# A cross-attention and expert feed-forward kernel: heads normalised three steps ahead, first expert tiles from three pairs of heads in banks of their own, and the last pairs' routing placed ahead of the gates

### Which function is being tuned?

```python
def xattn(v, k, bias, x1, x2, num_heads):          # v = layernorm(x), x1 = x2 = ctx
    kv = vr[:, :, :, None, :] * x2r[:, :, None, :, :]
    y = irfft(rfft(kv, n=2*L) * rfft(k, n=2*L)[None, :, None, None, :], n=2*L)[..., :L]
    y = y + kv * skip
    return einsum('bhijl,bhil->bhjl', y, x1r).reshape(B, D, L)

def ffn(x, w_gate, w1, w3, w2):                    # E, TOPK, H, I = 8, 2, 256, 512
    logits = 30.0 * tanh((x @ w_gate) / 30.0)
    probs = softmax(logits)
    weights = probs * (one_hot(top_k(probs, 2)[1], 8).sum(-2))
    for e in range(8):
        h = silu(x @ w1[e]) * (x @ w3[e])
        out = out + h @ w2[e] * weights[:, e:e + 1]

x = x + xattn(layernorm(x), k, fside, ctx, ctx, 8)
x = x + ffn(layernorm(x), w_gate, w1, w3, w2)
```

### What was edited?

The normalised head `xhat` has three buffers in place of two and is made one step earlier; the statistics of heads 2 and 3 are taken by VectorE ahead of the loop. The early tiles are named from the first three pairs (`EARLY_PAIR` 4 to 2) in three short pieces at heads 10, 11 and 12; their first two tiles are loaded at head 14 and transposed at head 15. Early tiles have several banks for their products in place of one each. In the lists behind the loop, the routing of the last two pairs stands ahead of the gates on ScalarE and VectorE, with halves of the early products between it on TensorE; GpSimd sends all six last heads before the first accumulating scatter. The filler rows are issued 5 by SyncE and 3 by ScalarE in place of 4 and 4.

```diff
     EARLY = 4
-    EARLY_PAIR = 4
+    EARLY_PAIR = 2
+    XH, FIRST = 3, 4
+    SP_FILLS = 5
...
-            xhat = sb("xhat", [P, 2, L], scope=mixing)
+            xhat = sb("xhat", [P, XH, L], scope=mixing)
...
+        early_a = [half[0], half[2], gate_ps[:, :], rank_ps[:, :]]
+        early_b = [half[1], half[3], mix_ps[:, :], half[1]]
...
+            def load_tile(s, q):
+                at = sp.value_load(tile_row[0:1, bass.ds(s, 1)], min_val=0, max_val=E * CAP + (SPARE - 1) * P)
+                after(sp, s_meta, s - 1)
+                after(sp, s_xTps, s - 1)
+                sp.dma_start(xin[:, q, :], regions[bass.ds(at, P), :]).then_inc(s_xin[q], 16)
+
             for t in range(H):
+                if t == H - 2:
+                    sp.wait_ge(s_taba, TABLE_A_ROWS)
+                    for h in range(2 * EARLY_PAIR + 2 - SLOTS, 2 * EARLY_PAIR + 2):
+                        scattered(sp, h)
+                    load_tile(0, 0)
+                    load_tile(1, 1)
...
             for s in range(2, EARLY):
                 load_tile(s, s % 2)
-            fill_behind(sp, 0)
+            store_xn(H - 1)
+            fill_behind(sp, 0, SP_FILLS)
             for h in range(H - SLOTS, H):
                 scattered(sp, h)
-            for part in range(2):
-                sp.wait_ge(s_fill[part], len(range(part, E, 2)) * 16)
+            sp.wait_ge(s_fill, E * 16)
+            sp.wait_ge(s_tabl, TABLE_L_STEPS)
             sp.wait_ge(s_fillw, SPARE * 16)
...
+                    if t % 2 == 1 and t + 4 < H:
+                        rstd_of(t + 3, 2)
                     products(t + 1, 1)
-                if t % 2 == 1 and t + 4 < H:
-                    rstd_of(t + 3, 2)
                 if t + 1 < H:
                     skip_in(t + 1)
-                if t >= 5:
+                if 5 <= t < H - 1:
                     send(t - 5)
 
             def add(s, q4, live=None):
@@ -504,15 +509,12 @@
                     in_=ys[q][:, :], in_offset=None, bounds_check=TOKENS - 1, oob_is_err=False,
                     compute_op=ALU.add).then_inc(s_add[q], 16)
 
-            send(H - 5)
             rstd2_of(PAIRS - 1)
-            send(H - 4)
-            send(H - 3)
+            for h in range(H - 6, H):
+                send(h)
             for h in range(H - 4, H):
                 pool.wait_ge(s_xst[h % 4], (h // 4 + 1) * 16)
             add(0, 0)
-            send(H - 2)
-            send(H - 1)
             steps(pool, add, [0], TILES, 1, 4)
 
...
+                if h < FIRST:
                     act.wait_ge(s_first, 2 * (h + 1))
                 act.wait_ge(s_rstd1, h + 1)
                 act.activation(nmr1[:, h % 2, :], nm1[:, a, :], ACT.Copy, scale=rstd1[:, a:a + 1]).then_inc(s_nmr1, 1)
                 act.wait_ge(s_nmr1, h + 1)
-                after(act, s_vcps, h - 1)
-                after(act, s_u, h - 1)
-                act.activation(xhat[:, h % 2, :], xr[:, h % RING, :], ACT.Identity, bias=nmr1[:, h % 2, :],
+                after(act, s_vcps, h - XH + 1)
+                after(act, s_u, h - XH + 1)
+                act.activation(xhat[:, h % XH, :], xr[:, h % RING, :], ACT.Identity, bias=nmr1[:, h % 2, :],
...
-                if t % 2 == 0 and is_pair((t - 4) // 2):
-                    take_xT2((t - 4) // 2)
-                if t + 2 < H:
-                    normalise(t + 2)
-                if t % 2 == 1 and is_pair((t - 3) // 2):
-                    make_rows((t - 3) // 2)
-                if t + 2 < H:
-                    take_vc(t + 2)
-                if t % 2 == 1 and is_pair((t - 5) // 2):
-                    weigh((t - 5) // 2)
-                if t + 4 < H:
-                    stats(t + 4)
-                if t + 1 < H:
-                    skip_matrix(t + 1)
-                if t % 2 == 0 and is_pair((t - 4) // 2):
-                    soften((t - 4) // 2)
-                if t % 2 == 0 and is_pair((t - 2) // 2):
-                    var2((t - 2) // 2)
+                if t % 2 == 0:
+                    if is_pair((t - 4) // 2):
+                        take_xT2((t - 4) // 2)
+                    if t + 3 < H:
+                        normalise(t + 3)
+                    if t + 2 < H:
+                        take_vc(t + 2)
+                    if t + 4 < H:
+                        stats(t + 4)
+                    if t + 1 < H:
+                        skip_matrix(t + 1)
+                    if is_pair((t - 4) // 2):
+                        soften((t - 4) // 2)
+                    if is_pair((t - 2) // 2):
+                        var2((t - 2) // 2)
+                else:
+                    if t + 4 < H:
+                        stats(t + 4)
+                    if t + 2 < H:
+                        take_vc(t + 2)
+                    if is_pair((t - 5) // 2):
+                        weigh((t - 5) // 2)
+                    if is_pair((t - 3) // 2):
+                        make_rows((t - 3) // 2)
+                        copy_rows((t - 3) // 2)
+                    if t + 1 < H:
+                        skip_matrix(t + 1)
+                    if t + 3 < H:
+                        normalise(t + 3)
 
...
 
+            def take_first_xT():
+
+                act.wait_ge(s_xTps, 2)
+                act.activation(xTe[:, :, :, :].rearrange("p q m t -> p (q m t)"), xT_bank[:, :], ACT.Copy).then_inc(s_xT, 2)
+
...
                 if not (isinstance(n, int) and n < 2):
                     loads(act, s_add, n - 2, q)
-                y = half[3] if isinstance(n, int) and n < EARLY else y_bank[q]
+                y = early_b[n] if isinstance(n, int) and n < EARLY else y_bank[q]
                 act.activation(ys[q][:, :], y[:, 0:L], ACT.Copy, scale=wt[:, q4, :]).then_inc(s_ys, 1)
 
 
+            take_first_xT()
             take_xT2(PAIRS - 2)
-            take_xT(0, 0)
             soften(PAIRS - 2)
+            var2(PAIRS - 1)
+            make_rows(PAIRS - 1)
+            weigh(PAIRS - 2)
+            copy_rows(PAIRS - 1)
+            take_xT2(PAIRS - 1)
+            take_xT(2, 0)
+            soften(PAIRS - 1)
             gate(0, 0)
-            var2(PAIRS - 1)
-            weigh(PAIRS - 2)
-            make_rows(PAIRS - 1)
-            take_xT(1, 1)
-            take_xT2(PAIRS - 1)
-            weigh_y(0, 0)
-            soften(PAIRS - 1)
+            weigh(PAIRS - 1)
             gate(1, 1)
-            take_xT(2, 0)
-            weigh(PAIRS - 1)
+            gate(2, 0)
+            take_xT(3, 1)
+            fill_behind(act, SP_FILLS, E)
             act.wait_ge(s_mixps, H)
             act.wait_ge(s_base, H)
             act.wait_ge(s_z, H * LB)
+            gate(3, 1)
+            weigh_y(0, 0)
             high_chunks(act, 0)
-            fill_behind(act, 1)
-            gate(2, 0)
-            take_xT(3, 1)
             weigh_y(1, 1)
             high_chunks(act, 1)
-            gate(3, 1)
             weigh_y(2, 2)
             high_chunks(act, 2)
             take_xT(4, 0)
...
                 return link
 
-            def table_early(link):
+            def table_full(link):
+
+                link(dve.tensor_scalar(full_s[:, :], cnt_a[:, :], P.bit_length() - 1, None, ALU.logical_shift_right))
+                link(dve.tensor_tensor_scan(upto[:, :], one_row[:, :], full_s[:, :], 0.0, ALU.mult, ALU.add))
+                link(dve.tensor_scalar(left[:, :], full_s[:, :], -float(P), float(CAP), ALU.mult, ALU.add))
+
+            def table_past(link):
 
                 K = EARLY
                 pst, psn = past[:, 0:K, :], past_n[:, 0:K, :]
-                link(dve.tensor_copy(full_i[:, :], cnt_a[:, :]))
-                link(dve.tensor_scalar(full_s[:, :], full_i[:, :], P.bit_length() - 1, None, ALU.logical_shift_right))
-                link(dve.tensor_copy(full[:, :], full_s[:, :]))
-                link(dve.tensor_tensor_scan(upto[:, :], one_row[:, :], full[:, :], 0.0, ALU.mult, ALU.add))
                 link(dve.tensor_tensor(pst, tile_f[:, 0:K].unsqueeze(2).to_broadcast([1, K, E]),
                                        upto[:, :].unsqueeze(1).to_broadcast([1, K, E]), ALU.is_ge))
-                link(dve.tensor_tensor(psn, pst, full[:, :].unsqueeze(1).to_broadcast([1, K, E]), ALU.mult))
-                link(dve.tensor_reduce(eid[:, 0:K], pst, AX.X, ALU.add))
+                link(dve.tensor_tensor(psn, pst, left[:, :].unsqueeze(1).to_broadcast([1, K, E]), ALU.mult))
                 link(dve.tensor_reduce(first[:, 0:K], psn, AX.X, ALU.add))
+
+            def table_early(link):
+
+                K = EARLY
+                link(dve.scalar_tensor_tensor(tile_row[:, 0:K], first[:, 0:K], -float(P), tile_after[:, 0:K],
+                                              ALU.add, ALU.add))
+                link(dve.tensor_reduce(eid[:, 0:K], past[:, 0:K, :], AX.X, ALU.add))
                 link(dve.tensor_scalar(tile_expert[:, 0:K], eid[:, 0:K], float(E - 1), None, ALU.min))
```

(235 more changed lines are left out.)

62 lines of the change are left out of this document (8 added, 54 removed).

### What did one profiled run look like?

How to read it: one execution, slowest core, us unless ns; L and a number is a source line. 1 busy time by engine, 2 the same in 40 slices (tenths; PEclk the granted TensorE clock), 3 DMA queues, 4 the chain that set the end, 5 groups by cost and what they waited for, 6 DMA issues and landing times.

```text
span 385.3 us, 6395 instructions
## 1 busy us (share of the span) xinstructions
PE 338.0 (88%) x1463; PEld 237.3 (62%) x1464; DVE 214.6 (56%) x517; ACT 149.1 (39%) x398; POOL 176.1 (46%) x157
## 2 busy tenths in 40 slices
PE   1888999799988929678699999999999999999990
PEld 0443655455544415345478888888888888888870
DVE  3479899969989972225667753333333333333320
ACT  3563765647544213363266422222222222222210
POOL 5555968898989722424113322233333222333331
PEclk9999999989999975689999999999999999999996
DMA  4799976667742121216222233333223332322100
GB/s 135 209 263 351 298 235 223 196 207 216 241 164 68 56 65 41 88 33 165 38 55 32 52 55 57 52 53 53 41 41 53 54 55 45 55 40 40 23 2 0
DMA packets 37896, 39.99 MB, mean 104 GB/s; under 512 B 5360, under 2 KB 32752, under 8 KB 37872
## 3 DMA queue, kind: packets, MB, share of 16 engines
q1 hardware_dynamic: 30144, 30.75, 26.7%
q0 software_dynamic: 7152, 8.43, 13.2%
q10 hardware_dynamic: 576, 0.53, 0.5%
HBM read 26.14 MB, written 16.56 MB: 111 GB/s over the span
## 4 chain that ended last, share of the span: by engine, by line
PE 55%; DVE 6%; issue 5%; ACT 2%; POOL 2%; DMA 1%; POOLq 1%; SPq 0%; DVEq 0%; ACTq 0%
PE conv_ps L1129 25%; PE rank_ps L1171 8%; PE gate_ps L1171 8%; PE mix_ps L1161 4%; PE conv_ps L1109 4%; PE conv_ps L1171 2%; PE vc_ps L1097 2%; DVE z L743 2%; POOL kv L443 1%; PE conv_ps L1023 1%; PE gate_ps L1049 1%; ACT W13h L292 1%; DMA out_dram<-ys,idx 1%; DVE W13l L297 1%; DVE gT L942 1%
## 5 line engine op out<-in xcount | busy, mean ns | idle before, releaser
L502 POOL DMA_INDIRECT out_dram<-ys,idx x39 | 60.7, 1558 | 148.8 <-ACT ys L664 141.2
L1023 PE MATMUL conv_ps<-kv,toep 128*128 128x512 f32 x192 | 91.3, 621 | 0.8 <-ACT bias_pp L614 0.8
L942 DVE COPY gT<-mix_ps 128x512 f32<-128x512 f32 x35 | 24.2, 692 | 92.3 <-PE mix_ps L1161 92.3
L1129 PE MATMUL conv_ps<-W13h,xTh 128*128 (+1 forms) x140 | 64.1, 458 | 0.0
L443 POOL TENSOR_TENSOR kv<-vcT 128x1024 f32<-128x1024 f32 x30 | 57.9, 1953 | 6.5 <-ACT vcT L549 5.6
L1023 PEld LDWEIGHTS conv_ps<-kv,toep 128*128 128x128 f32 x192 | 36.2, 198 | 38.6 <-issue 37.4
L1129 PE MATMUL conv_ps<-W13h,xTl 128*128 (+1 forms) x140 | 55.4, 396 | 0.0
L1129 PE MATMUL conv_ps<-W13l,xTh 128*128 (+1 forms) x140 | 55.3, 395 | 0.0
L743 DVE TENSOR_TENSOR z<-conv_ps,vcT 128x1024 f32<-128x1024 f32 x32 | 38.9, 1217 | 10.7 <-PE conv_ps L1023 10.5
L466 POOL DMA_INDIRECT regions<-rows,dest x32 | 31.8, 992 | 23.5 <-DVE dest L816 16.1
L749 DVE TENSOR_REDUCE mixT<-z 128x128 f32<-128x1024 f32 x32 | 39.0, 1220 | 1.1
(11 more groups left out here) (155 smaller groups left out, 453.1 us busy)
## 6 DMA issues: line engine op xcount, KB each, us to landing
W<-in_L_ffn_w_dram SPq DMA_DIRECT2D x24, 512.0 KB, 5.9
xin<-regions SPq DMA_DIRECT2D x39, 129.0 KB, 2.5
xr<-in_x_dram SPq DMA_DIRECT2D x16, 128.0 KB, 3.2
cr<-in_ctx_dram SPq DMA_DIRECT2D x16, 128.0 KB, 3.5
kpad<-in_L_xattn_k_dram SPq DMA_DIRECT2D x16, 128.0 KB, 3.3
toep<-kpad SPq DMA_DIRECT2D x16, 128.0 KB, 2.8
out_dram<-xn SPq DMA_DIRECT2D x16, 128.0 KB, 3.0
regions<-filler SPq DMA_DIRECT2D x11, 129.0 KB, 3.1
```

The lines of the kernel that those rows point to most:

```text
L502: pool.indirect_dma_start(out=out_rows, out_offset=bass.IndirectOffsetOnAxis(ap=idx[q4][:, :], axis=0), in_=ys[q][:, :], in_offset=None, b ...
L942: dve.tensor_copy(gT[:, q].rearrange("p m t -> p (m t)"), g).then_inc(s_gT, 1)
L1023: mm = pe.matmul(conv_ps[m][:, c * 512:(c + 1) * 512], toep[:, h % 3, (m - n) * P:(m - n + 1) * P], kv[:, h % 2, n].rearrange("p b j i -> ...
L1129: mm = pe.matmul(bank, x_part[:, r, m, :], w_part, start=(m == 0 and w_part is high and x_part is xTh), stop=(m == LB - 1 and x_part is xTl))
```

### How fast was the old version?

| what | value |
|---|---|
| median of 3 runs | 387.32 us (386.42 to 388.08) |
| profiled execution | time 387.02 us, span 385.3 us |
| TensorE busy | 338.0 us, 88% |
| VectorE busy | 214.6 us, 56% |
| GpSimd busy | 176.1 us, 46% |
| ScalarE busy | 149.1 us, 39% |
| mean granted TensorE clock | 0.951 of full speed |

### What was expected?

VectorE was taken to pace the heads, the change acting mainly on the passage to the expert tiles: 18 us there plus 3 us in the loop, 387.3 - 21 = 366 us, range 359 to 375 us.

### What happened to the run time?

Run time went down by 6.7%.

The changed kernel takes 360.84 us (median of 4 runs, 360.45 to 362.37) against 386.87 us before: a ratio of 0.933 (0.929 to 0.937), 26 us less. The profiled execution of the changed kernel took 362.37 us, with a span of 360.6 us and a mean granted clock of 0.987.

A forecast was written before the change was run, and what follows sets the result against it.

The forecast's parts named there:

- 3 us from the loop: Attention loop: VectorE nearly full, paces the heads; TensorE's 7.2 us of waits largely slack; removing them counted as only 3 us.
- 18 us from the passage: From last convolution to first steady expert product: 38 us against 56, so 18 us less.
- The 6.1 us of waiting for the first tile's rows go: Behind the last convolution: rows loaded and transposed inside the loop, so TensorE's 6.1 us wait goes.
- Early products run at half clock behind that wait: After the first-tile wait, granted clock 0.50: four early products take 3.77 us instead of 1.96 us.
- The last pair is chosen near 149 us: Routing behind the loop: last pair's choice estimated near 149 us instead of 167.8 us, with separate banks.
- The work left for TensorE is 31 us: Passage: twelve groups of about 2 us plus some 7 us of transposes and routing, 31 us.
- 7 us for waits, scatters and half-clock work: Passage: 7 us added for waits for gates, last scatters and weight chunks, and some half-clock work; 38 us in all.
- the border that the prediction used: End of TensorE's last convolution, near 136.7 us, from which the passage of 55.8 us was counted.
- The strongest way to end slower: Loop and fifth tile: reordered programs starve each head's products by half a microsecond, scatters delay the tile; about 390 us; slower 0.03.

### Why the time fell, and where the prediction was right and wrong

The kernel takes 360.8 us in place of 386.9. The prediction was 366 us: 3 us from the loop and 18 us from the passage between the loop over heads and the steady expert tiles. The total came out near because two terms missed in opposite directions, as said below.

**The main cause is the passage: the order of the engines' lists behind the loop, which mixed the last pairs' routing and the early tiles so that each waited for the other, and the late rows of the first tile.** With the first tiles loaded behind the loop again, but the new lists and banks kept, the kernel took 368.0 us, and with the loop part alone (a third buffer for the normalised head and its earlier normalisation) 382.6 us, so the new lists, banks and the shorter table are worth 14.6 us by themselves. Separate banks with the old lists changed nothing (377.6 us against 377.4), so it is the new order, with these banks, that pays. The banks are what lets TensorE compute three tiles ahead of their gates; a new order without them was not tried. Early first tiles alone, in the kernel before, gave 9.2 us, and on top of the new lists 7.2 us.

How the passage divides, in us, at the moment when VectorE starts to choose the last pair's experts:

| kernel | last sum of the loop to last choice | last choice to first steady product | sum |
|---|---|---|---|
| before | 24.9 | 24.7 | 49.5 |
| early first tiles, old lists | 11.3 | 24.0 | 35.3 |
| new lists and banks, late first tiles | 15.1 | 19.8 | 34.9 |
| changed | 7.9 | 19.9 | 27.7 |

The choice comes sooner by either part of the change; the stretch behind it shrinks only with the new lists. Measured from the last sum, each part gives some 14 us alone and 7 us on top of the other, so they remove in part the same waits.

The mechanism is seen in the kernel before, TensorE's list behind the loop:

```profile
157.50 3.77 PE L1109 MATMUL conv_ps<-W,xTe 128*128 x4 [3.29 <-ACT xTe L645]
...
161.92 1.06 PE L1041 MATMUL gate_ps<-ident,rows 128*128 128x128 f32 x4
```

The last pair's rows were ready at 155.8 us, but their transposes (L1041) stood behind an early product that waited 3.3 us for its tile and then ran at the low clock, and started at 161.9. In the changed kernel they start as soon as the rows are there:

```profile
142.49 1.08 ACT L578 ACTIVATE rows<-xn,nmr,rstd 128x256 f32<-128x256 f32 x2
...
143.94 0.60 PE L1080 MATMUL gate_ps<-ident,rows 128*128 128x128 f32 x4
```

ScalarE's order has a cost of its own. In the kernel before, the softmax of the last pair stands between two gates, and ScalarE loads a function table anew each time it goes from one to the other, three times behind the loop at 1.28 us. Here are the second and the third, the copy of the third early tile that stands behind them, and TensorE's wait for it:

```profile
166.25 1.28 ACT L595 ACT_TABLE_LOAD   x1
167.78 1.28 ACT L655 ACT_TABLE_LOAD   x1
169.56 0.38 ACT L645 ACTIVATE xTe<-vc_ps 128x256 f32<-128x256 f32 x1
170.73 3.45 PE L1109 MATMUL conv_ps<-W,xTe 128*128 x4 [1.48 <-ACT xTe L645]
```

With both softmaxes ahead of the gates there is one such load, at 146.90 us. What these loads are worth by themselves was not tried. Nor were GpSimd's new order and the new split of the filler rows; but in the kernel before, the fifth tile is transposed at 185.76 us without a wait for its rows, so late scatters did not hold the steady tiles there.

Point by point:

- *The 6.1 us of waiting for the first tile's rows go.* Right; no such wait is left.
- *Early products run at half clock behind that wait, and the full clock comes back.* Right: four products take 1.88 us in place of 3.77, and the granted clock from 140 to 150 us is 1.00 in place of 0.50. From the end of the last convolution to the first steady product TensorE is busy 27.5 us in place of 38.3 and idle 2.8 us in place of 17.9. The Trainium skill, TensorE: Matmul & The Clock Gate, section "HAM oscillation — how this bites in real kernels", describes a wait for a transfer behind which the next products run cold; the trace of the kernel before agrees, with 3.77 us for four products behind the wait of 6.1 us. But the clock alone is worth little: with six products that nobody reads in the wait, the first early products ran at full clock and the kernel gained 1.6 us (384.6 us). With 13 of them the clock was 0.95 on average over the passage, and the stretch from the first tile's transpose to the first steady product was still 45.3 us in place of 49.7, as the waits between engines stayed.
- *The last pair is chosen near 149 us.* It is 146.9 us.
- *The work left for TensorE is 31 us, plus 7 us for waits, scatters and half-clock work: 38 us from the last convolution.* This is the mis-sized term. From the end of the last convolution (136.5 us) to the first steady product are 30.2 us. Both halves were too large: the work is 27.5 us in place of 31, and what is left idle is 2.8 us in place of 7. The longest waits from 136 to 180 us are these, in the view of TensorE's waits of the changed kernel:

```profile
PE conv_ps L1183 <- DVE xTl L962: 1.4, 1, 1.4
PE vc_ps L1110 <- DMA xin<-regions: 1.3, 1, 1.3
```

- *The loop gives 3 us, as VectorE paces the heads and TensorE's waits are largely slack.* With the loop part alone it holds in size: the kernel took 382.6 us, 4 us less, and the loop was 3.5 us shorter. Removing 7.2 us of TensorE's waits for the normalised head gave 3.5 us, so about half of them was slack. In the changed kernel the step fails, and that the sum came out near is partly luck: the last convolution ends at 136.5 us against 136.3 before, so by the border that the prediction used the loop gave nothing and the passage 26 us. The changed kernel has one head of 7.09 us at the low clock (5.40 at the full one), table steps in the loop, and 6.5 us of waits for VectorE's sums from 20 to 145 us, against 1.5 us before. The last sum of the loop ends 3.9 us sooner only because the table of 18 VectorE steps, 3.6 us, no longer stands in the last head.
- *The strongest way to end slower, new stalls in the loop and scatters that hold the fifth tile back.* The kernel was not slower; the fifth tile waits 1.3 us for its rows. New stalls in the loop did come, as just said, and ate what the loop part gave.

The undivided table shows why it was cut up. Left whole at head 12, in the old loop, it made TensorE wait 3.4 us, and the loop was 5.6 us longer. What stays open is how much of this the division saves and how much the nine steps in place of 18; that was not tried.

### What carries over to other kernels?

Where two stages meet, look for the chain that is both long and latency-bound (here the routing of the last pairs) and put it first in every engine's list, with independent bulk work behind it; here separate buffers alone bought nothing while the order stayed. Start the next stage's first loads as early as their data allow, even at the price of fewer inputs, and split the bookkeeping that this needs over several steps of the loop. Here the lowered clock in the gap was mostly a symptom: filling one wait with idle products gave 1.6 us, while the new order and the early rows shortened the passage by 22. And when a step is moved out of the last turn of a loop, compare the turns before it too: the end of this loop came 3.9 us sooner although the loop up to its last turn had not become shorter.

### What did the runs show of the hardware?

A VectorE instruction on four numbers took 4.58 us in the kernel with early first tiles alone, where the same kind takes about 0.15 us otherwise. It reads two tensors of SBUF, and it ended at 114.96 us, just after GpSimd's two products (111.06 to 114.92 us). With separate banks added, the same instruction took 4.58 us again. The changed kernel shows the same, smaller, with both inputs of its table steps in SBUF:

```profile
104.80 0.80 DVE L855 TENSOR_TENSOR past<-tile_f,upto 1x32 f32<-1x32 f32 x1
105.64 0.65 DVE L857 TENSOR_TENSOR past_n<-past,left 1x32 f32<-1x32 f32 x1
```

Its GpSimd at that time:

```profile
103.62 1.94 POOL L449 TENSOR_TENSOR kv<-vcT 128x1024 f32<-128x1024 f32 x1
105.53 0.72 POOL L459 TENSOR_TENSOR u<-xhat,cr 128x256 f32<-128x256 f32 x1
```

The first ends 0.04 us and the second 0.04 us behind GpSimd's. The Trainium skill, SBUF — State Buffer, section "🔬 SBUF: two separate sides", says that a VectorE instruction with two SBUF inputs and a GpSimd instruction that reads SBUF hold a shared port pair exclusively, for the whole instruction; these rows agree. Two things they leave open. The long subtraction began at 110.38 us, 0.68 us ahead of GpSimd's products, while GpSimd was issuing a scatter. And at head 15 of the changed kernel with late first tiles the same two steps took 0.18 us each, though both began during a GpSimd instruction on 128x2 elements (128.47 to 129.20 us). So a tiny VectorE step can cost as much as the large GpSimd products that it meets, but not every meeting costs.
